# Gate logits of a mixture-of-experts layer: the high and low halves of the gate side by side in one 128-column operand

## The edit

The two parts of the gate lie side by side in one tile of 128 columns. For each of the four chunks, one matmul multiplies the high part of the tokens by both parts of the gate at once (128 columns) and one multiplies the low part of the tokens by the high part of the gate into the right half. The logits so lie in two halves of 64 columns; VectorE copies both with the positions (192 columns where it copied 128), and one new VectorE operation adds the halves before the maximum.

```diff
-        gate = [st.sbuf(f"gate_{part}", [P, KD, EXPERTS], F32R) for part in ("hi", "lo")]
+        gates = st.sbuf("gates", [P, KD, 2 * EXPERTS], F32R)
+        gate = [gates[:, :, i * EXPERTS : (i + 1) * EXPERTS] for i in range(2)]
...
-        routed = st.sbuf("routed", [P, 2 * EXPERTS])
+        routed = st.sbuf("routed", [P, 3 * EXPERTS])
+        logits = st.sbuf("logits", [P, EXPERTS])
...
-        LOGITS, POS = slice(0, EXPERTS), slice(EXPERTS, 2 * EXPERTS)
+        LOGITS, LOW_PART, POS = slice(0, EXPERTS), slice(EXPERTS, 2 * EXPERTS), slice(2 * EXPERTS, 3 * EXPERTS)
...
                 for c in range(KD):
-                    last = split_product(nc, ps_m[:, LOGITS], (x1_t[:, 0, c, :], x1_t[:, 1, c, :]), (gate[0][:, c, :], gate[1][:, c, :]), c == 0, c == KD - 1)
+                    nc.tensor.matmul(ps_m[:, 0 : 2 * EXPERTS], x1_t[:, 0, c, :], gates[:, c, :], start=c == 0, stop=False, skip_group_check=True)
+                    last = nc.tensor.matmul(ps_m[:, LOW_PART], x1_t[:, 1, c, :], gate[0][:, c, :], start=False, stop=c == KD - 1, skip_group_check=True)
                 last.then_inc(gate_done, 1)
...
-                    nc.scalar.activation(score_exp[:], routed[:, LOGITS], ACT.Exp, bias=logit_max[:], accum_out=score_sum[:]).then_inc(score_done, 1)
+                    nc.scalar.activation(score_exp[:], logits[:], ACT.Exp, bias=logit_max[:], accum_out=score_sum[:]).then_inc(score_done, 1)
...
                     dve.wait_ge(routed_done, n)
-                    nc.vector.tensor_reduce(logit_max[:], routed[:, LOGITS], AX.X, ALU.max, negate=True).then_inc(lmax_done, 1)
+                    nc.vector.tensor_tensor(logits[:], routed[:, LOGITS], routed[:, LOW_PART], ALU.add).then_inc(logits_done, 1)
+                    dve.wait_ge(logits_done, n)
+                    nc.vector.tensor_reduce(logit_max[:], logits[:], AX.X, ALU.max, negate=True).then_inc(lmax_done, 1)
...
-                nc.vector.tensor_copy(routed[:], ps_m[:, 0 : 2 * EXPERTS]).then_inc(routed_done, 1)
+                nc.vector.tensor_copy(routed[:], ps_m[:, 0 : 3 * EXPERTS]).then_inc(routed_done, 1)
```

More of the change, by code:

```diff
@@ L563, in attend @@
         route_step, chosen_done, hit_step, mask_done = (st.sem(n) for n in ("route_step", "chosen_done", "hit_step", "mask_done"))
+        logits_done = st.sem("logits_done")
         pos_done, routed_done, seen_done, hit_pos_done, pos_k_done = (st.sem(n) for n in ("pos_done", "routed_done", "seen_done", "hit_pos_done", "pos_k_done"))
@@ L821, in act_turns @@
                     nc.scalar.copy(wo[0][:], wo_raw[:]).then_inc(setup_act, 1)
-                    nc.scalar.copy(gate[0][:], gate_raw[:]).then_inc(setup_act, 1)
+                    nc.scalar.copy(gate[0], gate_raw[:]).then_inc(setup_act, 1)
                 if live(mode, jl, 0):
@@ L969, in read_routed @@
                 dve.wait_ge(pos_done, n)
-                nc.vector.tensor_copy(routed[:], ps_m[:, 0 : 2 * EXPERTS]).then_inc(routed_done, 1)
+                nc.vector.tensor_copy(routed[:], ps_m[:, 0 : 3 * EXPERTS]).then_inc(routed_done, 1)
                 see_mask(dve)
             else:
-                nc.vector.tensor_copy(routed[:, LOGITS], ps_m[:, LOGITS]).then_inc(routed_done, 1)
+                nc.vector.tensor_copy(routed[:, 0 : 2 * EXPERTS], ps_m[:, 0 : 2 * EXPERTS]).then_inc(routed_done, 1)
         def read_last_positions(dve):
@@ L1184, in _ @@
                 nc.gpsimd.tensor_tensor(wo[1][:], wo_raw[:], wo[0][:].bitcast(F32), ALU.subtract).then_inc(weight_step, 1)
-                nc.gpsimd.tensor_tensor(gate[1][:], gate_raw[:], gate[0][:].bitcast(F32), ALU.subtract).then_inc(weight_step, 1)
+                nc.gpsimd.tensor_tensor(gate[1], gate_raw[:], gate[0].bitcast(F32), ALU.subtract).then_inc(weight_step, 1)
                 pool_norm(pool, 0, 0, 0, QT * (HEADS - 1))
```

## The computation

```python
x = _layernorm(x + attention(x), axis=-1)
xf = x.reshape(-1, D)                     # 8192 tokens x 512
logits = xf @ gate_w.T                    # 8192 x 64
scores = softmax(logits, axis=-1)
gate_vals, idx = top_k(scores, 6)
onehot = (idx.reshape(-1)[:, None] == arange(64)[None, :])
pos = cumsum(onehot, axis=0) - 1          # the token's place in its expert's buffer
keep = pos < 128
```

## The kernel as it stood

| | before |
|---|---|
| median of 3 runs | 3533.01 us (3530.25 to 3540.6) |
| the profiled execution | 3525.75 us, span 3524.0 us |
| PE / DVE / ACT / POOL busy, whole span | 92% / 71% / 55% / 39% |
| 1500 to 2000 us: PE / DVE / ACT / POOL busy | 471.43 / 458.78 / 394.18 / 336.80 us |
| granted clock, 700 to 2290 us | 0.99 |

### Profiler output for the unedited kernel

How to read it: one execution, slowest core, us unless ns; L and a number is a source line. 1 busy time by engine, 2 the same in 40 slices (tenths; PEclk the granted TensorE clock), 3 DMA queues, 4 the chain that set the end, 5 groups by cost and what they waited for, 6 DMA issues and landing times. The chain is left out here.

```text
span 3524.0 us, 57474 instructions
## 1 busy us (share of the span) xinstructions
PE 3232.5 (92%) x17410; PEld 2582.9 (73%) x17410; DVE 2501.6 (71%) x3686; ACT 1951.9 (55%) x3427; POOL 1381.0 (39%) x2129
## 2 busy tenths in 40 slices
PE   8999995899999999999999997859999999999985
PEld 7888884677777777767777775648888888888874
DVE  6777775799999999989999995325555555555453
ACT  2222223778778777778788774214444444444343
POOL 0000000136667676666667666632222222222221
PEclk9999997999999999999999998989999999999997
DMA  6666666455665656565665654247777777777675
GB/s 252 224 225 228 219 232 165 116 155 156 160 163 159 163 153 171 152 167 157 159 164 158 164 153 157 81 120 208 215 214 217 214 211 212 210 215 213 183 273 156
DMA packets 338382, 644.68 MB, mean 183 GB/s; under 512 B 39056, under 2 KB 137936, under 8 KB 333536
## 3 DMA queue, kind: packets, MB, share of 16 engines
q1 hardware_dynamic: 300000, 574.51, 53.1%
q0 software_dynamic: 35840, 50.60, 8.2%
q10 hardware_dynamic: 2304, 16.78, 1.1%
HBM read 422.90 MB, written 219.09 MB: 182 GB/s over the span
## 5 line engine op out<-in xcount | busy, mean ns | idle before, releaser
L874 ACT ACTIVATE sh_plain_room<-att_ps_s,att_neg_max 128x1024 f32<-128x1024 f32 x512 | 570.7, 1116 | 148.4 <-DVE att_neg_max L986 132.9
L986 DVE TENSOR_REDUCE att_neg_max<-att_ps_s 128x1 f32<-128x1024 f32 x512 | 600.8, 1215 | 43.4 <-PE att_ps_s L759 41.8
L759 PE MATMUL att_ps_s<-sh_room 64*128 64x512 f32 x3072 | 431.5, 412 | 71.3 <-ACT sh_plain_room L874 36.7
L1074 POOL DMA_INDIRECT slots<-att_entry,att_slot x384 | 422.1, 1099 | 155.0 <-issue 99.9
L759 PEld LDWEIGHTS att_ps_s<-sh_room 64*128 64x128 f32 x3072 | 288.0, 187 | 175.9 <-issue 142.0
L928 DVE SCALAR_TENSOR_TENSOR sh_plain_room<-sh_plain_room,att_weight 128x1024 f32<-128x1024 f32 x256 | 346.7, 1354 | 9.1
L86 PE MATMUL exp_ps_ab<-sh_room 128*128 128x512 f32 x792 | 323.4, 408 | 17.1 <-DVE sh_plain_room L225 7.4
L1537 POOL DMA_INDIRECT total<-exp_ye,exp_rows x64 | 107.6, 1681 | 552.0 <-ACT exp_ye L1431 433.3
L88 PE MATMUL exp_ps_ab<-sh_room 128*128 128x512 f32 x792 | 312.2, 394 | 0.0
L87 PE MATMUL exp_ps_ab<-sh_room 128*128 128x512 f32 x792 | 311.7, 394 | 0.0
L717 PE MATMUL att_ps_t<-att_ident,sh_plain_room 128*128 128x128 f32 x2048 | 289.7, 279 | 18.2 <-ACT sh_room L818 18.2
(11 more groups left out here) (270 smaller groups left out, 8147.6 us busy)
## 6 DMA issues: line engine op xcount, KB each, us to landing
sh_plain_room<-in_w_t SPq DMA_DIRECT2D x64, 1408.0 KB, 6.3
sh_room<-k_parts SPq DMA_DIRECT2D x260, 256.0 KB, 5.3
sh_room<-v_parts SPq DMA_DIRECT2D x64, 1024.0 KB
sh_room<-q_parts SPq DMA_DIRECT2D x260, 128.0 KB, 4.9
v_parts<-proj_v_out SPq DMA_DIRECT2D x64, 512.0 KB, 3.3
x_parts<-att_x_t SPq DMA_DIRECT2D x64, 512.0 KB, 2.9
sh_plain_room<-in_w_t SPq DMA_DIRECT2D x64, 512.0 KB, 4.3
sh_room<-x_parts SPq DMA_DIRECT2D x15, 2048.0 KB, 12.7
```

What stands on the lines that cost most here:

```text
L759: last = nc.tensor.matmul(ps_s[s][:, cols], q_buf[q % 2][rows, q_part, q_cols], k_buf[q % 2][rows, k_part, cols], start=m == 0, stop=m == 2)
L874: nc.scalar.activation(prob[s][i][:], ps_s[s][:], ACT.Exp, bias=neg_max[:, s, i : i + 1], accum_out=total).then_inc(exp_done[s], 1)
L986: nc.vector.tensor_reduce(neg_max[:, s, i : i + 1], ps_s[s][:], AX.X, ALU.max, negate=True).then_inc(max_done[s], 1)
L1074: nc.gpsimd.indirect_dma_start(slots, bass.IndirectOffsetOnAxis(ap=slot[four][:, c : c + 1], axis=0), entry[four][:, c, :], None, bounds_c ...
```

## Forecast, written ahead of the run

VectorE and ScalarE were taken to bound each attention tile, so TensorE's saving gains nothing; VectorE's 0.31 us less 0.23 us slack delays a tile by 0.08 to 0.1 us, about 6 us over 64 tiles: 3539 us, range 3526 to 3553.

## Timing with the edit

Run time stayed within half a per cent, up by 0.25%.

| | before | after |
|---|---|---|
| median of 14 runs | 3533.7 us (3524.96 to 3540.6) | 3542.71 us (3534.81 to 3547.64) |
| the profiled execution | 3525.75 us, span 3524.0 us | 3542.88 us, span 3541.2 us |
| ratio | | 1.0025, 95% interval 1.0016 to 1.0034 |

The change makes the kernel 0.25% slower: by the medians 9.0 us, by the interval 5.7 to 12.0 us.

The account below looks back on a forecast made before the run.

Parts of the forecast that it names:

- The sign: Whole kernel: forecast slower, 3539 us; chance of slower by over 0.3% 0.30, within 0.3% 0.56, faster by over 0.3% 0.14.
- what sets the pace: Attention stage, from the gate to TensorE's wait for the heads' low part: VectorE and ScalarE set the end.
- the slack: Between the maximum's end on VectorE and ScalarE's exponential: 0.23 us free per tile, leaving 0.08 to 0.1 us of delay.
- the same sum: Attention stage: 0.31 us per tile on VectorE, less 0.23 us of slack, over 64 tiles about 6 us.
- TensorE's saving: Gate product: four of twelve matmuls removed, 0.44 us per tile or nothing, 28 us over 64 tiles, all becoming waiting.
- VectorE's cost: Copy of the logits and new sum before the maximum: together 0.31 us more per tile on VectorE.
- The wider copy: VectorE's copy of the logits: 64 columns more than 128 should cost about 0.07 us per tile.
- the dependent sum: VectorE before the maximum: the new sum must complete first, and such a dependent pair starts 0.24 us apart.

## Looking back

### Why the prediction was right, and which term was too small

The forecast was slower by about 6 us, 3539 us in a range of 3526 to 3553; the kernel took 3542.71 us against 3533.7, 9.0 us more (5.7 to 12.0 by the interval). The sign, what sets the pace and the size of every term but one came out; the slack taken off was twice what there was. That 3539 lies so near is in part luck: with the slack at its true size the same sum gives 0.22 us a tile, 14 us and about 3547, and the attention stage did grow by 12.5 us, but the whole kernel by less.

**The main cause, shown.** The new sum of the two halves on VectorE delays the maximum of the logits; ScalarE, which takes its instructions in order, waits for that maximum and hands the delay on to the two casts behind the exponential, and so to the output product. ScalarE's exponential followed the instruction ahead of it by 0.09 us before the change and by 0.31 us after it, and the usual tile grew by the same 0.22 us, from 24.26 to 24.48. With the sum alone left out the 63 tiles of the attention stage took 1543.0 us, as before the change (1543.6), against 1556.1 with it. With the sum kept and the exponential alone moved behind the casts they took 1536.1.

**TensorE's saving: right.** The prediction said that a product of 128 columns may start as soon after its neighbour as one of 64, that a tile then saves 0.44 us on TensorE, and that it would all turn into waiting, because the output product waits for VectorE's low part of the heads in nearly every tile. The gate product went from 1.34 to 0.89 us. Undoing this alone, with twelve narrow products in the new layout, left the usual tile at 24.48 us and the time at 1.0028 and 1.0038 of before in two such kernels (1.0025 for the change). What was missed is the place of the new waiting. It arose earlier, at VectorE's copy of the logits, which TensorE needs before it may overwrite the bank with the next heads: 37.0 us in 1400 where it had been 8.7, and 10.5 and 8.9 us with the twelve narrow products put back. TensorE started on the heads 0.15 us after the end of that copy in the kernel before as well, so the saving ended there. The wait for the low part of the heads did grow, from 40.0 to 48.2 us, but it is as long without the saving (48.0 and 46.7 us), and 38.0 us with the saving and no sum: that growth is the delay from VectorE.

**VectorE's cost: right.** The wider copy was put at 0.07 us and the dependent sum at 0.24. The copy's record grew from 0.28 to 0.34 us and the sum starts 0.25 us ahead of the maximum; the maximum comes 0.33 us later after the copy (median of all tiles: 0.31 to 0.64) where 0.31 was forecast.

**The slack: put at twice its size.** Here the sum was mis-sized. The prediction took that much of the later maximum as free: the time from the end of the maximum's record to the start of the exponential, 0.23 us. So it let 0.08 to 0.1 us through. But part of it is no slack. From the start of the maximum to the start of an exponential that waits for it pass 0.34 us, of which its record fills 0.22: 0.12 us are the hand-over to ScalarE. Before the change that distance was 0.45 us, so 0.11 us were spare, and 0.33 less 0.11 gives the 0.22 us that every usual tile grew. Over the 56 of the 63 distances that have the regular pattern (all but the first and the last six) this is 12.3 us, against 12.5 us measured in the stage. The hand-over has a place in the Trainium skill, "Perfetto Trace Analysis", section on DVE and Act engine instructions: a record ends when the write is acknowledged, and the semaphore becomes visible to other engines only after that. The trace agrees that there is a gap behind the record, 0.12 us; how much of it is the semaphore and how much the start of ScalarE's own instruction, no run here separates.

**No further slack behind it: shown.** A second dependent sum ahead of the first cost 0.26 us a tile, all of its distance, and 16.2 us in the stage.

**A reading that is too wide.** That TensorE and VectorE are both over 90% busy in the attention stage holds for 1500 to 2000 us (94% and 92%); from 700 to 2290 us VectorE is 87% busy. The sum does not use it.

**Left open.** The stage grew by 12.5 us and the medians by 9.0. The interval reaches 12.0, and the five other kernels also came out lower against before than their attention stages say, by 1.5 to 6.9 us (with the sum left out, -4.8 us by the medians and -0.6 us in the stage; with a second sum, 21.8 and 28.7 us). What lies outside the 63 tiles took 1980.4 us in the trace of the kernel before, 1985.1 in that after, and between 1973.6 and 1989.7 in the other five, so single traces scatter there by more than the difference. All six comparisons rest on the same one trace of the kernel before; why they lie to the same side is not explained.

### What to carry to other kernels

Where engines take their instructions in order and wait for each other in every tile, price a change on the chain of one tile and not by busy time: about 29 us less of TensorE's time (0.45 us a tile) bought nothing in the usual tile here, 0.33 us of VectorE a tile cost two thirds of itself. When slack is read between a record on one engine and its waiter on another, take off the hand-over first, as found where the waiter really waits. And look at what stands behind the waiter: an instruction whose result is wanted two turns later, here the exponential, should not stand in the queue ahead of what the next engine is waiting for; moving it gave back more (20.0 us in the stage) than the change had cost (12.5 us).

### What the runs showed of the hardware

- In a row of fp32r matmuls, each with its own load of 128x128 weights, at a granted clock of 0.99 (the 2.4 GHz level), eight products, alternately of 128 and of 64 columns, took 0.89 us, and twelve of 64 columns 1.34 us: 0.111 us each on average in both rows. The loads of weights start 0.11 us apart in both. Those of 512 columns start 0.23 us apart. The second 64 columns were free in this mix; what sets the 0.111 us, the load of weights or the product, was not isolated. The eight transposes of 128 columns that follow on TensorE, float32 with a load each, take 0.85 us to the next product (1502.69 to 1503.54), 0.106 us each. The Trainium skill, "VectorE: DVE Perf Modes", section on the TRN2 errata, gives a matmul max(60, 6+FD) cycles, by which an estimate for 64 and 128 columns is 0.029 and 0.056 us; here, with a load of weights for every product, neither is reached, and the measurement decides.
- A VectorE sum of two 128x64 float32 operands has a record of 0.225 us. The formula that the Trainium skill has in the same section for such a sum, (N+151)/0.96 ns, gives an estimate of 0.224 us for N of 64; the trace agrees. An instruction that waits for the sum starts 0.25 to 0.26 us after the sum's start; where the next one does not need the result, as from the maximum to the weight (1505.16 to 1505.30), 0.14 us.
- From the start of a 0.22 us VectorE record to the start of the ScalarE instruction that waits for it pass 0.34 us (median of all tiles in the changed kernel), 0.12 us of it behind the record's end. From the end of VectorE's copy to the start of the TensorE product that waits for it pass 0.15 us.
